# Last stage: probabilities split before they are turned, turned by DMA transposition, value products one block later

### What does this kernel compute?

```python
encR = jnp.einsum('bnd,de->bne', encoding, R)
scores = jnp.einsum('bnd,bmd->bnm', encR, encoding)
A = jax.nn.softmax(scores + mask, axis=2)          # causal
return jnp.einsum('bnm,bmd->bnd', A, encoding)
...
x = _layernorm(x + _L1_attn_ref(x, L1_attn_R), axis=-1)
x = _layernorm(x + _L1_ffn_ref(x, L1_ffn_W_fc, L1_ffn_W_proj), axis=-1)
```

### What was edited?

ScalarE now makes the f16 high part (`ph`) and VectorE the low part (`pl`) of the probabilities in SBUF, in pieces of up to 1,024 columns. The sync queue turns each piece with a transposing DMA into `pth` and `ptl`, which now hold a whole block each, in two buffers. TensorE no longer turns probabilities. The value products of block u - 1 are issued after the scores of block u + 1. `prob`, `ph` and `pl` are single buffers; a piece of a new block is written once the transfers of the block before have landed. The PSUM banks of the other turns are fixed, some waits follow the new order, the loads of the next sequence go between the transfers of this one, and the last normalisation writes in place (`r4` instead of `fin`).

```diff
+            def turn_p(b, u):
+
+                if b > 0 or u > 1:
+                    sp.wait_ge(o_ready.sem, o_ready.at(b, u - 1))
+                for src, dst, done, ins in ((ph, pth, ph_done, pth_in), (pl, ptl, pl_done, ptl_in)):
+                    for i in range(pieces(u)):
+                        tiles = slice(8 * i, min(8 * i + 8, u + 1))
+                        sp.wait_ge(done.sem, done.at(b, piece_at(u, i) + 1))
+                        sp.dma_start(dst[u % 2][:, tiles, :], src[:, P * tiles.start:P * tiles.stop], transpose=True
+                                     ).then_inc(ins[u % 2].sem, 16)
...
+            def high_p(b, u, i):
+                at = slice(8 * P * i, min(8 * P * i + 8 * P, P * (u % TILES + 1)))
+                act.wait_ge(exp_done.sem, exp_done.at(b, u + 1))
+                if b > 0 or u > 0:
+                    turned(act, pth_in, *before(b, u))
+                act.activation(ph[:, at], prob[:, at], ACT.Copy).then_inc(ph_done.sem, 1)
...
-            def turn_p(b, u, q):
-                for j in range(min(4, u + 1 - 4 * q)):
-                    at = P * (4 * q + j)
-                    ins = pe.transpose(ps_t[q % 2][:, P * j:P * j + P], prob[u % 2][:, at:at + P], m["ident"][:, :])
-                ins.then_inc(t_ready.sem, 1)
...
+            def values(b, u):
+                turned(pe, pth_in, b, u)
...
+                for t in range(u + 1):
+                    pe.matmul(out, pth[u % 2][:, t, :], vh[:, t, :], start=t == 0, stop=False)
+                    pe.matmul(out, pth[u % 2][:, t, :], vl[:, t, :], start=False, stop=False)
+                turned(pe, ptl_in, b, u)
+                for t in range(u + 1):
+                    ins = pe.matmul(out, ptl[u % 2][:, t, :], vh[:, t, :], start=False, stop=t == u)
+                ins.then_inc(o_ready.sem, 1)
...
             def attend(b, u, last):
...
                 pe.wait_ge(exp_done.sem, exp_done.at(b, u + 1))
-                turn_p(b, u, 0)
...
                 if u + 1 < TILES:
+                    if u % 4 == 3:
+                        projected(b, (u + 1) // 4)
                     scores(b, u + 1)
...
+                if u > 0:
+                    values(b, u - 1)
+                if part and part[0] == "feed":
+                    turn_inputs(*part, 1, b)
+                if u == TILES - 1:
+                    values(b, u)
...
+            def low_p(b, u, i):
+                at = slice(8 * P * i, min(8 * P * i + 8 * P, P * (u % TILES + 1)))
+                dve.wait_ge(ph_done.sem, ph_done.at(b, piece_at(u, i) + 1))
+                if b > 0 or u > 0:
+                    turned(dve, ptl_in, *before(b, u))
+                dve.tensor_tensor(pl[:, at], prob[:, at], ph[:, at], SUB).then_inc(pl_done.sem, 1)
```

More of the change, by code:

```diff
@@ L1477, with pieces, piece_at @@
 LEVELS = spike_levels()
[L1480 to L1489, removed]
+def pieces(u):
+    return u % TILES // 8 + 1
+def piece_at(u, i):
+    return sum(pieces(v) for v in range(u)) + i
+PIECES = piece_at(TILES, 0)
 ORDER = [("attend", 0), ("attend", 1), ("attend", 2)]
@@ L1502 @@
 EXPS_BEHIND = 1
+PARTS_BEHIND = (3, 5)
 FED_BY = {u: sum(kind == "feed" for kind, _ in ORDER[:ORDER.index(("attend", u))]) for u in range(TILES)}
@@ L1529, in layer1 @@
         eh, el = sb("eh", [P, KC, GW], F32R), sb("el", [P, KC, GW], F32R)
-        nmax, ssum = [sb(f"nmax{i}", [P, 1], F32) for i in range(2)], [sb(f"ssum{i}", [P, 1], F32) for i in range(2)]
+        nmax, ssum = [sb(f"nmax{i}", [P, 1], F32) for i in range(2)], [sb(f"ssum{i}", [P, 1], F32) for i in range(3)]
         rinv = sb("rinv", [P, 1], F32)
-        prob = [sb(f"prob{i}", [P, S], F32) for i in range(2)]
-        pth, ptl = [sb(f"pth{i}", [P, GW], F16) for i in range(2)], [sb(f"ptl{i}", [P, GW], F16) for i in range(2)]
+        prob = sb("prob", [P, S], F32)
+        ph, pl = sb("ph", [P, S], F16), sb("pl", [P, S], F16)
+        pth, ptl = [sb(f"pth{i}", [P, TILES, P], F16) for i in range(2)], [sb(f"ptl{i}", [P, TILES, P], F16) for i in range(2)]
         r = [sb(f"r{i}", [P, D], F32) for i in range(2)]
@@ L1545, in layer1 @@
         fve, frstd = sb("fve", [P, 4], F32), sb("frstd", [P, 4], F32)
-        fin = sb("fin", [P, 4, D], F32)
         ps_s = ctx.enter_context(nc.psum_tensor("c_ps_s", [P, S], F32))
@@ L1560, in layer1 @@
         s_ready, max_done, exp_done = sig("s_ready", TILES), sig("max_done", TILES), sig("exp_done", TILES)
-        t_ready, pth_done, ptl_done = sig("t_ready", QUADS), sig("pth_done", QUADS), sig("ptl_done", QUADS)
+        ph_done, pl_done = sig("ph_done", PIECES), sig("pl_done", PIECES)
+        pth_in, ptl_in = ([sig(f"{name}{i}", 16 * PIECES // 2) for i in range(2)] for name in ("pth_in", "ptl_in"))
         o_ready, rinv_done, r_done = sig("o_ready", TILES), sig("rinv_done", TILES), sig("r_done", TILES, TILES)
@@ L1585, in bank, with hidden_bank, turn_banks, before @@
             return {"m": ps_m, "t0": ps_t[0], "t1": ps_t[1]}[name]
[L1587 to L1598, removed]
+        def hidden_bank(f):
+            return ps_t[f % 2]
+        def turn_banks(kind):
+            return ("t0", "t1") if kind == "prep" else ("t1", "m")
+        def before(b, u):
+            return (b, u - 1) if u else (b - 1, TILES - 1)
+        def turned(eng, ins, b, u):
+            eng.wait_ge(ins[u % 2].sem, ins[u % 2].at(b, 16 * sum(pieces(v) for v in range(u % 2, u + 1, 2))))
         def batches(eng, turn):
@@ L1603, in batches, with load @@
                 turn(b, b == 0, b == B - 1)
-        E_BANKS = ("t1", "m")
+        E_BANKS = ("m", "t0")
         @block.sync
         def _(sp):
+            def load(b, g):
+                sp.wait_ge(r_done.sem, r_done.at(b, 4 * g + 4 - TILES))
+                sp.dma_start(x2[g][:, :, :], dr["x2"][b * S + g * GW:b * S + g * GW + GW, :].rearrange("(j p) d -> p j d", p=P)
+                             ).then_inc(got[g].sem, 16)
+            def turn_p(b, u):
[7 more added lines that the diff above has]
+                                     ).then_inc(ins[u % 2].sem, 16)
             routed(sp)
+            for g in range(GROUPS):
+                load(0, g)
             for b in range(B):
[L1611 to L1615, removed]
+                for u in range(TILES):
+                    turn_p(b, u)
+                    if u % 4 == 1 and u > 1 and b + 1 < B:
+                        load(b + 1, u // 4 - 1)
+                    if u == 1 and b > 0:
+                        load(b, GROUPS - 1)
         @block.gpsimd
@@ L1634, in split_values, with finish @@
                 pool.tensor_tensor(vl[:, at, :], x[:, :, :], vh[:, at, :], SUB).then_inc(vl_done.sem, 1)
-            def finish(b, g, first):
+            def finish(b, g):
                 pool.wait_ge(fmv_done.sem, fmv_done.at(b, g + 1))
-                if not first:
-                    pool.wait_ge(out_done.sem, out_done.at(b, 16 * g))
                 pool.tensor_tensor(fve[:, :], fmv[:, :, 1:2].rearrange("p j a -> p (j a)"), m["eps"][:, :].broadcast_to([P, 4]), ADD
@@ L1647, in finish @@
                 pool.nop(nofuse=True)
-                pool.dma_start(dr["out"][b * S + g * GW:b * S + g * GW + GW, :].rearrange("(j p) d -> p j d", p=P), fin[:, :, :]
-                               ).then_inc(out_done.sem, 16)
+                pool.dma_start(dr["out"][b * S + g * GW:b * S + g * GW + GW, :].rearrange("(j p) d -> p j d", p=P),
+                               r4[:, :].rearrange("p (j d) -> p j d", j=4)).then_inc(out_done.sem, 16)
             def turn(b, first, last):
@@ L1654, in turn @@
                         part, group = TURNED_IN.get(i, (None, 0))
-                        if part == "prep" and not (last and i == TILES - 1):
+                        if part == "prep" and i < TILES - 1:
                             split_values(b, group)
-                        deviation(b, i)
+                        if i > 0:
+                            deviation(b, i - 1)
+                        if i == TILES - 1:
+                            deviation(b, i)
+                            if not last:
+                                pool.wait_ge(o_ready.sem, o_ready.at(b, TILES))
+                                split_values(b, group)
                     if kind == "feed" and not (first and i == 0):
-                        finish(b, i - 1, first and i == 1)
+                        finish(b, i - 1)
             routed(pool)
@@ L1663, in _ @@
             batches(pool, turn)
-            finish(B - 1, GROUPS - 1, False)
+            finish(B - 1, GROUPS - 1)
             pool.wait_ge(out_done.sem, 16 * GROUPS * B)
@@ L1669, in _ @@
         def _(act):
[L1670 to L1673, removed]
             def exps(b, u):
@@ L1677, in exps, with high_turned @@
                 w = P * (u % TILES + 1)
-                act.activation(prob[u % 2][:, 0:w], ps_s[:, 0:w], ACT.Exp, bias=nmax[u % 2][:, :], accum_out=ssum[u % 2][:, :]
```

(198 more changed lines are left out.)

### Where does the old version spend its time?

One profiled execution on the slowest core, in us unless ns is written; L12 is line 12 of the kernel. 1 busy time (PEld: TensorE's weight loads), 2 busy tenths in 40 slices (PEclk: granted clock), 3 DMA queues, 4 the chain that ended last, 5 costly groups with the idle time before them and its releaser, 6 DMA issues.

```text
span 1847.3 us, 37820 instructions
## 1 busy us (share of the span) xinstructions
PE 1666.5 (90%) x14536; PEld 1458.9 (79%) x14536; DVE 1204.9 (65%) x2591; ACT 868.7 (47%) x1587; POOL 539.2 (29%) x752
## 2 busy tenths in 40 slices
PE   4999999999944999997799998999989999899995
PEld 3888888888843888886688887887878888788884
DVE  3688888888857666665545556655666646666465
ACT  3555555555524333433355355553555535555353
POOL 0245445454554444444211012111111111111111
PEclk8999999999966999999799999999999999999997
DMA  3121221222213222221100000000000000000000
GB/s 104 31 93 52 66 82 65 72 69 69 71 39 95 70 67 68 70 70 54 36 13 12 12 24 24 13 23 12 23 24 12 24 12 24 12 13 1 12 13 23
DMA packets 56604, 77.02 MB, mean 42 GB/s; under 512 B 6990, under 2 KB 47567, under 8 KB 56304
## 3 DMA queue, kind: packets, MB, share of 16 engines
q1 hardware_dynamic: 46592, 48.13, 8.5%
q0 software_dynamic: 9840, 26.48, 4.1%
HBM read 48.12 MB, written 27.47 MB: 41 GB/s over the span
## 4 chain that ended last, share of the span: by engine, by line
PE 57%; DVE 5%; ACT 5%; issue 1%; DMA 0%; POOL 0%; DVEq 0%; ACTq 0%; POOLq 0%; SPq 0%
PE c_ps_s L89 4%; PE c_ps_t L1863 3%; PE c_ps_s L91 3%; PE c_ps_s L90 3%; PE c_ps_t L1864 3%; PE c_ps_t L1868 3%; PE c_ps_t L1762 3%; ACT c_prob L1678 3%; DVE c_nmax L1922 2%; PE c_ps_o L1775 2%; PE c_ps_o L1780 2%; PE c_ps_o L1776 2%; PE b_ps_y L91 2%; PE b_ps_y L90 2%; PE b_ps_y L89 2%; PE b_ps_h L91 2%
## 5 line engine op out<-in xcount | busy, mean ns | idle before, releaser
L1918 DVE TENSOR_TENSOR c_ptl<-c_ps_t,c_pth 128x512 f16<-128x512 f32 (+3 forms) x160 | 93.4, 605 | 118.2 <-ACT c_pth L1673 117.2
L1673 ACT ACTIVATE c_pth<-c_ps_t 128x512 f16<-128x512 f32 (+3 forms) x160 | 81.0, 534 | 168.7 <-PE c_ps_t L1762 168.7
L2024 DVE TENSOR_TENSOR c_hl<-c_sq,c_hh 128x512 fp32r<-128x512 f32 x128 | 88.5, 691 | 86.8 <-ACT c_hh L1727 85.9
L1621 POOL TENSOR_TENSOR c_ve<-c_mv,g_eps 128x1 f32<-128x1 f32 x64 | 13.5, 211 | 442.2 <-DVE c_mv L1991 442.2
L1775 PE MATMUL c_ps_o<-c_vh,c_pth 128*128 128x256 f16 x544 | 128.6, 275 | 10.4 <-ACT c_pth L1673 9.1
L1678 ACT ACTIVATE c_prob<-c_ps_s,c_nmax 128x128 f32<-128x128 f32 (+7 forms) x64 | 74.6, 1166 | 124.5 <-DVE c_nmax L1922 124.5
L1776 PE MATMUL c_ps_o<-c_vl,c_pth 128*128 128x256 f16 x544 | 127.9, 273 | 0.0
L89 PE MATMUL c_ps_s<-c_xh,c_eh 128*128 128x512 f32 (+3 forms) x320 | 121.6, 380 | 6.5 <-DVE c_el L1939 6.5
L1922 DVE TENSOR_REDUCE c_nmax<-c_ps_s 128x1 f32<-128x128 f32 (+7 forms) x64 | 82.3, 1286 | 63.2 <-PE c_ps_s L1757 63.2
L91 PE MATMUL c_ps_s<-c_xh,c_el 128*128 128x512 f32 (+3 forms) x320 | 117.0, 366 | 0.0
L90 PE MATMUL c_ps_s<-c_xl,c_eh 128*128 128x512 f32 (+3 forms) x320 | 116.7, 365 | 0.0
(11 more groups left out here) (359 smaller groups left out, 6012.7 us busy)
## 6 DMA issues: line engine op xcount, KB each, us to landing
b_xin<-routed SPq DMA_DIRECT2D x72, 129.0 KB, 2.1
a_raw<-in_xT_dram SPq DMA_DIRECT2D x32, 256.0 KB, 3.0
a_rows<-in_x_dram SPq DMA_DIRECT2D x16, 512.0 KB, 4.2
raw_w<-in_mw_dram SPq DMA_DIRECT2D x16, 512.0 KB
c_x<-x SPq DMA_DIRECT2D x16, 512.0 KB, 3.8
out_dram<-c_fin POOLq DMA_DIRECT2D x16, 512.0 KB, 3.4
s_table<-in_table_dram SPq DMA_DIRECT2D x1, 1313.5 KB, 6.0
x<-b_x,b_ids POOLq DMA_INDIRECT x72, 2.6
```

### How long did it take before?

| | before |
|---|---|
| time, median of 3 runs | 1849.91 us (1848.73 to 1850.69) |
| profiled execution, own time / span | 1849.1 us / 1847.3 us |
| mean granted TensorE clock, whole span | 0.964 |
| last stage, about 980 to 1847 us: PE busy | 810.2 us of 867.0 |
| last stage: VectorE / ScalarE / GpSimd busy | 523.3 / 419.2 / 127.2 us |
| last stage: mean busy share of the DMA engines | 0.05, 17 GB/s |
| last stage: mean granted TensorE clock | 0.99 |

### Did it help?

The edit saved 1.4% of the run time.

| | before | after |
|---|---|---|
| time, median (lowest to highest), 4 runs each | 1849.32 us (1846.77 to 1850.69) | 1823.58 us (1817.76 to 1826.86) |
| span of the profiled execution | 1847.3 us | 1821.6 us |
| last stage: PE busy / window | 815.2 of 873.0 us | 769.3 of 847.0 us |
| last stage: mean granted clock | 0.99 | 0.97 |

The ratio is 0.9859, 95% interval 0.9831 to 0.9886: faster by 1.4%. The figures of the last stage are taken here from 975 us to the end of each trace; the stage itself begins earlier, with its first score product at 887.85 us before and 889.35 us after.

The account below looks back on a forecast made before the run. TensorE, nearly always busy, was taken to bound the last stage: 1850 us, less 54 for the removed transpositions, plus 12 for added waits, gave 1808 us, with 1782 to 1890 us as range.

Parts of the forecast that it names:

- The removal: Last stage: taking 544 transpositions off TensorE saves about 54 us, scaled from eight that hold it for 0.79 us.
- The transfers fit into the lag of one block: Last stage: deferring the values gives each transfer one whole block, some 8 us at twelve tiles, to land.
- a 5 us occupation per piece: Sync queue: 5 us per 1,024-column piece makes 680 us, ending near 1930 us; any slower result had chance 0.29.
- Waits for exponentials of some 26 us: Between scores and next scores: the previous block's fewer value tiles leave some 26 us uncovered against 13.7, about 12 given back.
- the nine of each sequence: Last stage: nine blocks of each sequence wait 0.3 to 1.1 us between scores and the next scores.
- the fixed latency of about 1 us: Gap between scores and next scores: about 1 us fixed, on top of the cost per tile.
- the 0.27 us per tile: Gap between scores and next scores: maximum and exponential together take about 0.27 us per tile.
- the 13.7 us taken as the wait before: TensorE's 13.7 us wait at the transpositions in the window shown before the change, set against the 26 us forecast.
- The sum had no other wait: Last stage: beyond the 12 us given back between scores and next scores, the sum added no TensorE wait.
- The clock was left out of the sum: Last stage: TensorE was taken at a granted clock of 2.4 GHz, with no term for a slower clock.

### Why was the prediction right in direction, and where its sum was off?

The main cause: 544 transpositions of 128x128 leave TensorE, which bounds the last stage. Put back into the new kernel, with everything else as it is, they cost 40 us (1863.8 against 1823.6 us). That is more than the whole gain of 25.7 us; with them still on TensorE the new arrangement is 0.9% slower than the kernel before (ratio 1.0087, interval 1.0058 to 1.0117).

The sizes below are read from the starts of TensorE's instructions, from the first score product of the last stage to the end of each trace; waits above 0.15 us are counted apart.

- *The removal was put at 54 us, from eight transpositions in 0.79 us.* Too small: the 544 held TensorE for 61.4 us before, 0.113 us each. In a shorter group one can cost more than in a group of eight: a pair that starts at 1446.92 us lets the next instruction start at 1447.14 us, 0.11 us each. Put back into the new kernel they held it for 60.4 us, shortened its waits by 9.0 us and let its other products, with less time at 1.2 GHz, take 11.4 us less: 40 us net.
- *The transfers fit into the lag of one block.* Right for TensorE, which waited 0.7 us for them for certain and 3.6 us at most; a piece landed in 2.3 to 4.8 us, median 3.0 to 3.1. They held ScalarE and VectorE a little, 5.5 and 2.7 us, where a new piece could not be written before the old one had landed. The chance of a 5 us occupation per piece did not come: an issue held the sync queue 1.2 to 1.3 us in the median. The Trainium skill, "VectorE: DVE Perf Modes", section "The three transpose paths", has 1309 ns for one 128x128 bf16 block by DMA. Read as a price per block, in series, that figure gives an estimate of over 10 us for eight blocks; the trace does not agree with that reading, as eight blocks landed in 3.25 us in the median. The lag was needed, though: with the value products not put off the kernel took 37 us more, with 46.7 us of waits for transfers.
- *Waits for exponentials of some 26 us, in place of 13.7, so 12 us more.* Near, in part by luck: they came to 21.2 us in 25 waits, against 11.7 us before, 9.5 us more. Fewer blocks waited than the nine of each sequence that were forecast: the fixed latency of about 1 us that this sum took stood in no row, and behind the waiting blocks, all but one, 0.3 to 0.6 us is left over the 0.27 us per tile. And of the 13.7 us taken as the wait before, 9.2 us were for exponentials and 4.5 us for the low part of the projected keys.
- *The sum had no other wait.* This is the step that failed. Before, a block's transpositions stood between the projection of four new key tiles and the scores that use them, and covered part of the copies and subtractions that split the projected keys. With them gone, and with the splitting of the next block's probabilities and a normalisation queued ahead of it on ScalarE and VectorE, the wait for the low part rose, from 975 us on, from 8.4 to 27.8 us. With the projected keys split first the wait fell to 19.5 us and the kernel to 1803.2 us.
- *The clock was left out of the sum.* Behind gaps of about 2 us TensorE was often granted 1.2 GHz for a few microseconds: 34.1 us of the time from 911 us on against 6.8 us before. With the gaps filled with useless transpositions, which let no useful product start earlier, 10.2 us were left at that clock; the kernel was 14 us faster (1809.8 us); in the traces 10.5 of 14.9 us lie in the last stage. The Trainium skill, "TensorE: Matmul & The Clock Gate", section "Part 1: The HAM clock gate", says that an idle engine falls back to half rate; the rows agree in part: 0.51 to 0.52 was granted behind five of the nine gaps of 2.2 to 2.5 us, and full speed behind the other four.

Put together, 61.4 us went off. TensorE's waits rose from 45.2 to 70.1 us, 24.9 us more. Its remaining products held it 9.5 us longer (843.5 against 834.1 us); the score products alone, which stand behind the new waits, 9.4 us. And the stage began 1.5 us later. That leaves 25.5 us, against 25.7 between the two spans. The row of the trace before that follows the pair of transpositions from 1446.92 us:

```profile
1447.14 0.60 PE L1793 MATMUL c_ps_m<-g_ident,c_x 128*128 128x128 f32 x4
```

The forecast of 1808 us was 16 us too low: the waits were 12.9 us more than the 12 put in, the slower products 9.5 us and the later start 1.5 us, while the removal gave 7.4 us more than the 54 put in. Errors of opposite sign made the miss smaller than it could have been. No run separates the 8.3 us more of waits for the turned inputs of the feed-forward part (11.0 against 2.7 us).

### What carries over to other kernels?

Work taken off the limiting engine is worth its time only as far as it did not cover someone else's latency: before the sum, list for every removed instruction which wait began while it ran. After such a change look again at the order in the queues of the helping engines; here moving two small splittings ahead of work that was needed only later shortened the last stage by 18.7 us, beside the 25.7 us that the whole change gave. And look at a gap of TensorE twice, once as waiting and once for the clock behind it.

### What did the runs show of the hardware?

A DMA transposition in SBUF of 128 rows by 128 to 1,024 f16 columns landed in 2.3 to 4.8 us, in the median 2.35 us for 128 columns and 3.25 us for 1,024, close to the 3.1 us of a plain 256 KB load. It held the sync queue for 1.2 to 1.3 us an issue in the median, where a plain load took 0.58 us:

```profile
1492.19 2.57 SPq L1626 DMA_TRANSPOSE c_pth<-c_ph  x2
1494.81 2.66 SPq L1626 DMA_TRANSPOSE c_ptl<-c_pl  x2
1497.51 0.58 SPq L1615 DMA_DIRECT2D c_x<-x  x1
```

Gaps of 2.2 to 2.5 us were followed by a granted clock of 1.2 GHz in five places, but not in four others, among them one of 2.26 us before 1414.73 us. With no such gap above 1.5 us, when the projected keys were split first, half as much time was left at 1.2 GHz, 17.1 us. With three of the gaps filled by useless transpositions, the granted clock from 975 to 1195 us was 1.00, against 0.98 with the gaps open.
